# Leftover edge tiles of a graph attention aggregation: one body per tile instead of unrolled batches of five

## The diff under test

The setup counts leftover tiles instead of batches of five, which takes two vector instructions and two drains away. The loop over leftovers has one tile in its body instead of five unrolled ones, on GpSimd, ScalarE, VectorE and TensorE, and the gathers of leftover tiles are counted on one semaphore instead of five. The code stands once for each half of each written-out node tile: five node tiles (0, 1, two in the loop, 24) on most engines, in both layers.

```diff
-                    nc.vector.tensor_scalar(tl[0:NW, 2:3], tl[0:NW, 2:3], float(-SPAN), None, ALU.add)
-                    dve.drain()
-                    nc.vector.tensor_scalar(batches[0:NW, :], iota[0:NW, 0:-(-TE // BATCH)], float(BATCH), tl[0:NW, 2:3], ALU.mult, ALU.is_lt)
-                    dve.drain()
-                    nc.vector.tensor_reduce(tl[0:NW, 2:3], batches[0:NW, :], AX.X, ALU.add).then_inc(dve_steps, 1)
+                    nc.vector.tensor_scalar(tl[0:NW, 2:3], tl[0:NW, 2:3], float(-SPAN), 0.0, ALU.add, ALU.max).then_inc(dve_steps, 1)
...
-            got_x = [sem(f"ag{n}_xgot{m}") for m in range(BATCH)]
+            got_x = sem(f"ag{n}_xgot")
...
                         with eng.If(more > 0):
                             with eng.Fori(0, more) as j:
-                                for m in range(BATCH):
-                                    body(start(lo + SPAN + BATCH * j + m), off * BATCH + BATCH * j + m, off + j, m, g)
+                                body(start(lo + SPAN + j), off + j, g)
...
-                    def half_x(k, e, j, m, g):
+                    def half_x(k, e, g):
                         pool.wait_ge(idx_x_ready, e + 1)
                         hold(pool, SLOTS).then_inc(held_x, 1)
-                        gather(gbuf[2 * SLOTS], idx_x).then_inc(got_x[m], 16)
+                        gather(gbuf[2 * SLOTS], idx_x).then_inc(got_x, 16)
...
-                    def half_x(k, e, j, m, par, g):
+                    def half_x(k, e, par, g):
                         pe.wait_ge(wone_x_ready, e + 1)
                         pe.wait_ge(aux_x_ready, e + 1)
                         pe.wait_ge(held_x, e + 1)
-                        pe.wait_ge(got_x[m], 16 * j + 16)
+                        pe.wait_ge(got_x, 16 * e + 16)
```

More of the change, by code:

```diff
@@ L29 @@
 TCOL = TE + SPAN + 6
-BATCH = 5
 ROWSTEP = 8192
@@ L216, in setup @@
             itile = arena[:, 4608:4608 + NW]
-            batches = arena[:, 11024:11024 + -(-TE // BATCH)]
             gfwd = arena[:, 4700:4700 + QUAD]
@@ L1017, in _ @@
                     for g in range(2):
-                        lo = nc.s_assert_within(dve.value_load(lo_i[0:1, g:g + 1], min_val=0, max_val=TE), 0, TE + BATCH,
+                        lo = nc.s_assert_within(dve.value_load(lo_i[0:1, g:g + 1], min_val=0, max_val=TE), 0, TE + 1,
                                                 skip_runtime_bounds_check_because="a half starts in front of an edge tile, or behind the last")
@@ L1275, in start @@
             def start(k):
-                return nc.s_assert_within(k, 0, TE + BATCH, skip_runtime_bounds_check_because=
+                return nc.s_assert_within(k, 0, TE + 1, skip_runtime_bounds_check_because=
                                           "every half starts in front of an edge tile, or behind the last")
@@ L1565, in node_tile @@
                         pair(t, 9, par)
-                        leftover(dve, some, t, lambda k, e, j, m, g: half_x(k, e, t, g))
+                        leftover(dve, some, t, lambda k, e, g: half_x(k, e, t, g))
                         if before is not None:
@@ L1673, in node_tile @@
                                 residual(t, 1, i - 6)
-                        leftover(pe, some, t, lambda k, e, j, m, g: half_x(k, e, j, m, par, g))
+                        leftover(pe, some, t, lambda k, e, g: half_x(k, e, par, g))
                         for bank in (*agg[par], ps[4 + par]):
```

## The computation

```python
def gat_conv(x, edge_index, W, a_src, a_dst, bias, heads, out_ch, concat):
    n = x.shape[0]
    ei = _add_self_loops(edge_index, n)
    src, dst = (ei[0], ei[1])
    xl = (x @ W).reshape(n, heads, out_ch)
    alpha_src = jnp.einsum('nhc,hc->nh', xl, a_src)
    alpha_dst = jnp.einsum('nhc,hc->nh', xl, a_dst)
    e = jax.nn.leaky_relu(alpha_src[src] + alpha_dst[dst], 0.2)
    m = jax.ops.segment_max(e, dst, num_segments=n)
    e = jnp.exp(e - m[dst])
    s = jax.ops.segment_sum(e, dst, num_segments=n)
    alpha = e / (s[dst] + 1e-16)
    msg = xl[src] * alpha[:, :, None]
    out = jax.ops.segment_sum(msg, dst, num_segments=n)
    ...
h0 = x
h = gat_conv(x, edge_index, W1, a_src1, a_dst1, b1, HEADS, HID, True)      # 4 heads x 256
h = layer_norm(h, g1, be1)
h = jax.nn.relu(h)
h = h + (h0 @ Wr1 + br1)
h1 = h
h = gat_conv(h, edge_index, W2, a_src2, a_dst2, b2, 1, OUT_DIM, False)     # 1 head x 768
h = layer_norm(h, g2, be2)
h = h + (h1 @ Wr2 + br2)
```

## Baseline

| what | value |
|---|---|
| median of three runs | 2749.1 us (2747.25 to 2754.16) |
| the profiled execution | 2744.02 us, span in the trace 2742.3 us |
| TensorE (PE) busy | 80% of the span |
| VectorE (DVE) busy | 60% |
| GpSimd (POOL) busy | 49% |
| ScalarE (ACT) busy | 17% |
| DMA traffic | 604.60 MB, mean 220 GB/s |
| first aggregation | first L1534 at 722.7 us, last at 1512.9 us |
| second aggregation | first L1603 at 1958.1 us, last at 2721.2 us |

### Its profile

The page is one execution under the profiler, slowest core; times in us unless marked ns, Lnnn a source line. Parts: engine busy times, 40 slices in busy tenths (PEclk is TensorE's granted clock), DMA queues, the critical chain, the costliest instruction groups (busy, mean ns, idle before and its releaser), DMA issues. The chain is left out here.

```text
span 2742.3 us, 56532 instructions
## 1 busy us (share of the span) xinstructions
PE 2191.0 (80%) x16936; PEld 1541.4 (56%) x16937; DVE 1634.1 (60%) x4663; ACT 459.0 (17%) x974; POOL 1346.6 (49%) x1559
## 2 busy tenths in 40 slices
PE   1286888872999999999699288887488888888686
PEld 0186676751666666666366288886255455455343
DVE  6664777776567667765476555555355555554354
ACT  1242111112111221211011211111111111111111
POOL 1520000002888878786576200000488888888585
PEclk9999999985999999999799699998699999999798
DMA  3343444433899999998496444443688888888483
GB/s 114 124 172 123 141 143 143 142 108 129 307 338 321 330 330 334 332 329 302 157 317 209 147 146 144 143 144 114 195 286 282 290 295 284 283 293 271 146 289 119
DMA packets 205625, 604.60 MB, mean 220 GB/s; under 512 B 43612, under 2 KB 50944, under 8 KB 205423
## 3 DMA queue, kind: packets, MB, share of 16 engines
q0 software_dynamic: 113120, 380.96, 40.8%
q1 hardware_dynamic: 92302, 221.68, 24.2%
HBM read 628.84 MB, written 56.14 MB: 250 GB/s over the span
## 5 line engine op out<-in xcount | busy, mean ns | idle before, releaser
L1312 POOL DMA_INDIRECT whi<-xl_d,idx_t x686 | 744.9, 1086 | 161.2 <-issue 153.9
L199 POOL TENSOR_TENSOR spare<-spare 128x1 f32<-128x1 f32 x510 | 143.3, 281 | 943.6 <-DVE idx_t L1022 807.8
L1453 DVE TENSOR_TENSOR arena<-arena 128x256 f32<-128x256 bf16 (+1 forms) x1000 | 272.0, 323 | 285.1 <-PE ps L1663 241.0
L1603 PE MATMUL ps<-whi,arena 128*64 128x384 f32 x1600 | 316.7, 522 | 117.0 <-DMA whi<-xl_d,idx_t 79.3
L1312 POOL DMA_INDIRECT wlo<-xl_d,idx_t x294 | 336.0, 1143 | 84.2 <-issue 83.0
L1598 PE MATMUL ps<-whi,arena 128*64 128x256 f32 x2400 | 288.7, 389 | 44.8 <-DVE arena L1453 35.9
L1625 PE MATMUL ps<-whi,wlo 128*128 128x384 f32 (+1 forms) x1100 | 254.2, 371 | 0.0
L1598 PEld LDWEIGHTS ps<-whi,arena 128*64 128x64 f32 x2400 | 162.4, 138 | 142.9 <-issue 67.1
L1603 PEld LDWEIGHTS ps<-whi,arena 128*64 128x64 f32 x1600 | 107.2, 142 | 240.8 <-issue 181.0
L1598 PE MATMUL ps<-wlo,arena 128*64 128x256 f32 x1640 | 211.2, 390 | 18.5 <-DMA wlo<-xl_d,arena 14.8
L1625 PEld LDWEIGHTS ps<-whi,wlo 128*128 128x128 f32 x1100 | 191.5, 192 | 54.0 <-issue 45.1
(11 more groups left out here) (286 smaller groups left out, 3281.7 us busy)
## 6 DMA issues: line engine op xcount, KB each, us to landing
arena<-qrow_d SPq DMA_DIRECT2D x208, 256.0 KB, 3.4
arena<-hT_d SPq DMA_DIRECT2D x50, 384.0 KB, 3.1
arena<-in_x SPq DMA_DIRECT2D x48, 384.0 KB, 3.3
xl_d<-arena SPq DMA_DIRECT2D x50, 256.0 KB, 2.2
arena<-xl_d SPq DMA_DIRECT2D x25, 512.0 KB, 7.0
hT_d<-arena SPq DMA_DIRECT2D x25, 512.0 KB
arena<-hT_d SPq DMA_DIRECT2D x25, 512.0 KB, 3.6
wlo<-hT_d SPq DMA_DIRECT2D x25, 512.0 KB
```

The source lines that it names most:

```text
L199: return pool.tensor_tensor(spare[:, slot:slot + 1], spare[:, 7:8], spare[:, 7:8], ALU.mult)
L1312: return pool.indirect_dma_start(out=buf, out_offset=None, in_=xl_d[n][:, :], in_offset=bass.IndirectOffsetOnAxis(ap=ap, axis=0), bounds_c ...
L1453: last = nc.vector.tensor_tensor(wone[:, i % SLOTS, g, :, :], onehot[par][:, g, i, :].unsqueeze(1).to_broadcast([P, H, HALF]), w_w[par][:, ...
L1603: nc.tensor.matmul(rows_of(agg[par][b], g)[:, 0:CUT], weights[:, 0, :], rows[:, b * CUT:(b + 1) * CUT], start=begin, stop=False, skip_grou ...
```

## Measured

The changed kernel took 2672.34 us (median, 2668.15 to 2677.35), the kernel before in the same comparison 2748.18 us.

What follows compares the result with a forecast made beforehand. TensorE was taken to pace the first aggregation and GpSimd's gathers the second. About half a microsecond of setup and 10 us of shorter skips, nearly all on the path, gave 2739 us against 2748 us, range 2719 to 2753 us.

Steps and rivals of the forecast that it cites:

- the leftover code is never entered: Both aggregations: all 1000 gathers are ordinary ones, so every leftover is a count of zero and a branch over the code.
- a smoother branch could give 4 us at most in the first aggregation: First aggregation: TensorE, busy 596.11 of 600 us, sets the pace, so a smoother branch could give only 4 us.
- long gathers after a node tile's end are the price of skipping code: Second aggregation, GpSimd: jumping unrolled code makes gathers 0.4 and 0.7 us too long; shorter skip saves 10 us.
- the saving would come on the second aggregation's path, gather behind gather: Second aggregation: GpSimd's gathers follow without slack, so nearly all of the 10 us saved lies on the path.
- The setup: Setup: four short vector steps fall away, worth about half a microsecond.
- The rival: Second aggregation: skip costs the same, shifted code stalls GpSimd 0.5 us more per tile, 2762 us; slower by over 0.3%: 0.09.

## Review

### Why the prediction was wrong

**The main cause.** The old loop ran four padding tiles, one after another, in each aggregation. Only one half of the fifty reaches over more than ten edge tiles, and only by one tile, but the batch made it five. The padding gathers out-of-range rows and multiplies by zeros, so it changes nothing but the time. Setting the count back to five in the changed kernel, with its short code and its one semaphore, brought the time back to 2741.61 us, 0.18% under the kernel before. The node tile with the leftovers and the one behind it account for 73.3 of the 74.5 us by which the two traces differ.

**How it costs 74 us.** A leftover tile has one buffer, so VectorE's index, GpSimd's gather, the DMA and TensorE's products follow each other. A round took 7.36 us in the first aggregation and 6.67 us in the second ((2571.51 - 2544.83) / 4, from the L1614 rows of the timeline), and four of each make 56 us. Another 13.4 us are a refill: from the second leftover tile on, GpSimd has to wait for TensorE before it can start the next node tile's gathers, and that tile is then 7.3 and 6.1 us longer. With a count of two, one padding tile, the kernel took 2700.43 us, 28 us over the changed one, and each of three further tiles added 13.7 us. That leaves 4 us of the 73.3. They lie in the second aggregation's node tile 19 ahead of its padding: from the end of tile 18 to the first leftover's last product it took 34.72 us before and 30.65 us after. The three experiments that keep a leftover tile took 31.97 to 38.25 us there, in no order with their padding, so this part isn't shown to come from it.

**The forecast that the leftover code is never entered** was wrong, and everything else hung on it. It rested on the gathers counted by one name, 980 of them, which only shows that no ordinary gather is missing. With it the prediction put the leftovers' own time at nothing and looked for a gain in the setup and in skipped code alone. The leftover gathers carry another tile's name and stood apart, ten of them in the kernel before. The page itself had signs of it: the line of products out of `wlo` had 1640 matmuls beside 2400, together 40 more than the 4000 that an even count gives (after: 1608). And its slices show two holes. Traffic and clock of the page before:

```profile
PEclk9999999985999999999799699998699999999798
...
GB/s 114 124 172 123 141 143 143 142 108 129 307 338 321 330 330 334 332 329 302 157 317 209 147 146 144 143 144 114 195 286 282 290 295 284 283 293 271 146 289 119
```

and after:

```profile
PEclk9999999995999999999999599999699999999998
...
GB/s 111 122 175 120 147 141 144 142 132 84 281 341 329 326 334 327 332 329 328 297 333 194 157 147 144 144 146 127 173 277 271 288 286 282 286 281 290 275 287 116
```

The span is cut into 40 slices. Numbered from 0, slice 19 of the page before falls to 157 GB/s between 302 and 317, and slice 37 to 146 between 271 and 289, each with the clock at 7 tenths. After, they are 297 and 275.

**The forecast that a smoother branch could give 4 us at most in the first aggregation,** since TensorE is busy for 596.11 of 600 us, was bound to the stretch that was looked at, 700 to 1300 us, and the hole begins just behind it, at 1308.8 us. In that aggregation 36 us were saved in two node tiles.

**The forecast that long gathers after a node tile's end are the price of skipping code** was wrong. It took 10 us for that, from two gathers of 1.40 and 1.72 us (at 2293.95 and 2295.73 us) where others took 1.03 us. A kernel with as much skipped code as before took 2668.71 us, no more than the changed one, and with all leftover code taken out a gather at such a place still took 1.57 us.

The trace of the kernel before spoke against it too. Counted in order from the aggregation's first gather, those two are the 18th and 19th of the 20 gathers of their node tile, and GpSimd comes to the leftover code only behind the 20th. The 20th, and behind the skipped code the first of the next node tile:

```profile
2297.76 1.05 POOL L1312 DMA_INDIRECT wlo<-xl_d,idx_t  x1 [0.30 <-issue]
...
2299.19 1.03 POOL L1312 DMA_INDIRECT whi<-xl_d,idx_t  x1 [0.15 <-issue]
```

From the end of one to the start of the other 0.38 us pass. That is also the median in this place over the node tiles of the second aggregation, and the median ahead of the 3rd, 5th or 7th gather, where no code is skipped. The end of a node tile on TensorE, at 2276.79 us, lay 17 us back, as GpSimd runs ahead. What does run beside the two long gathers is VectorE's work on the output of the node tile before:

```profile
2294.55 0.96 DVE L1538 TENSOR_TENSOR arena<-arena,vec 128x768 f32<-128x768 f32 x1
2295.59 0.96 DVE L1543 TENSOR_TENSOR arena<-arena 128x768 f32<-128x768 f32 x1
```

Of the second aggregation's 500 ordinary gathers, 35 overlap in time with L1538 or L1543, and every one of them took 1.40 us or more (median 1.64 us); of the other 465 only 18 took more than 1.3 us (median 1.03 us). With all leftover code taken out it is 40 of 40. So the long gathers go with these VectorE instructions and not with the code; that the instructions delay the gathers isn't shown, as no run moved them.

**The forecast that the saving would come on the second aggregation's path, gather behind gather,** was not tested: no run made the gathers shorter. The sum was to come out at 10 us faster, and the kernel became 76 us faster. That the direction was right was luck: the causes it named, with the semaphores, are worth at most 9 of these 76 us.

**The setup:** the forecast of about half a microsecond from the vector steps that fell away stands. VectorE is busy 68.52 us in the first 100 us against 69.02 us, too little to be seen in the time.

**The rival,** a stall moved by shifted code to 2762 us, did not come. Code length, layout and the semaphores together are worth 1 to 9 us by the run with the count of five (0.03 to 0.34%), and the run with unused copies shows nothing of code length.

### What to carry to other kernels

Before calling a branch dead, count what its own instructions did, by their line and by the tile that only they use, and look over the whole stage for the slice that dips; a quiet window beside the hole proves nothing. Before laying an odd row to a branch, count where on its own engine it stands, as an engine that runs ahead is elsewhere than TensorE. Padding a rare, serial path up to a batch is not made cheap by its being rare: without a second buffer each padding item costs a full round trip, and the first one that blocks the producer's queue also costs the refill of the pipeline behind it.

### What the runs showed of the hardware

A gather that fetches nothing keeps GpSimd as long as a full one: 1.06 us in the first aggregation's padding and 1.03 us in most of the second's, against a median of 1.03 us for an ordinary one. Over 1308 to 1318 us the view of the DMA shows two of them with 0.00 MB moved and a median of 2.2 us from issue to landing. The Trainium skill ("DMA: Bandwidth & Descriptors", section "Anatomy of one DMA — SWDGE (gpsimd) path") gives a DMA issued by GpSimd a fixed part of about 2.0 us that doesn't depend on its size. The trace's 2.2 us for no bytes agree with that.

The padding also slowed what little TensorE had to do. In the first aggregation of the kernel before, the eight products of the first leftover tile, at 1307.04 us, took 1.94 us at a granted clock of 1.00 (2.4 GHz), and those of the first padding tile, at 1312.69 us, took 3.64 us at 0.50 (1.2 GHz). So about 1.7 us of each 7.36 us round are the lower clock. The Trainium skill ("TensorE: Matmul & The Clock Gate", section "What's actually happening") says that the clock is gated by how busy TensorE was recently. The trace agrees: from 1308.8 to 1338.4 us the engine was busy for 14.75 of 29.6 us and idled about 3.70 us ahead of each group of products, where it had been busy for all of a node tile's 31.30 us at a clock of 1.00.
